# Grouping of key blocks, pieces of the FFN, placement of the projection tiles and loading of the weights in a two-layer transformer kernel

### Which function is being tuned?

```python
def layer0(x):
    xn = layernorm(x)
    a = values(xn) @ w_o.T            # softmax over an axis of one head: all ones
    h = layernorm(xn) * gamma + beta
    z = silu(h @ dequant(fc1) + b1) @ dequant(fc2) + b2   # int32 weights, scale per 128 rows
    return x + a + (xn + 0.5 * z)

def layer1(x):
    xn = layernorm(x)
    q, k, v = split(xn @ w_qkv)       # 16 heads of 64
    p = softmax(causal(q @ k.T / 8))
    a = (p @ v) @ w_proj.T + b_proj
    h = quant_fp8(relu(xn @ w1.T + b1))
    return x + a + quant_f16(h @ quant_fp8(w2).T + b2)
```

### What does the change do?

- A step becomes a group of two key blocks: scores of four banks, and for blocks off the diagonal one exponential over 128 x 2048. The products of a group follow one group later. There is one set of four score banks.
- FFN work and projection tiles are cut into pieces of four matmuls; 8 pieces go ahead of the first group and the others are evened out over the 160 groups, projection tiles included. A projection tile of a finished strip comes after every second FFN tile.
- XO has four buffers instead of two, in the place of the queries of strip 0; loads of x1 and stores of the result go through SyncE's queue.
- wab is gone: tiles of w1 and the projection weights are loaded straight from the float32 input by GpSimd's queue, which casts to bf16, into the same four buffers WR.
- VectorE does the mask and the end of the head pair before the FFN tiles of the group.

The core of the diff:

```diff
+def groups():
+    return [(s, p, k) for s in range(NS) for p in range(NP) for k in range(0, 4 * s + 4, 2)]
+def pieces(kind):
+    return 8 if kind == "f2" else 2
 def plan():
...
+    def pick():
+        nonlocal nf, since
+        while ready and nf >= done_ffn[ready[0]]:
+            s = ready.pop(0)
+            pj.extend(("pj", s, d) for d in range(NCH))
+        if pj and (since >= PJ_GAP or nf == len(ffn)):
+            since = 0
+            return pj.pop(0)
+        if nf < len(ffn):
+            since += 1
+            nf += 1
+            return ffn[nf - 1]
+        return None
...
+    pre = take(PRE)
     for t in range(n):
...
+        if t - 2 in ends:
+            ready.append(ends[t - 2])
+        upto = PRE + ((t + 1) * (total - PRE)) // n
+        per.append(take(upto - given))
+        given = upto
+    post = take(10 ** 6)
...
+PRE = 8
+PJ_GAP = 2
...
-    c.wab = dram("wab", [40 * 128, D], BF16, "Internal")
...
-    c.PT = at("PT", 3072, BF16, RP)
-    c.RR = at("RR", 512, F32, RP + 6 * KB)
-    c.XO = at("XO", 1024, F32, RP + 8 * KB)
+    c.PT = at("PT", 4096, BF16, RP)
+    c.RR = at("RR", 512, F32, RP + 8 * KB)
+    c.XO = at("XO", 2048, F32, RX)
...
 # SyncE
+    def load_x1(k):
+        s, d = divmod(k, NCH)
+        if k >= 4:
+            e.wait_ge(c.sOU[k % 4], 16 * (k // 4))
+        e.dma_start(out=c.XO[:, 512 * (k % 4):512 * (k % 4 + 1)],
+                    in_=c.x1sp[:, 4096 * s + W * d:4096 * s + W * (d + 1)]
+                    ).then_inc(c.sXL[k % 4], 16)
+    def store(k, n):
+        s, d = divmod(k, NCH)
+        e.wait_ge(c.sFE, n + 1)
+        e.dma_start(out=c.out[:, 4096 * s + W * d:4096 * s + W * (d + 1)],
+                    in_=c.XO[:, 512 * (k % 4):512 * (k % 4 + 1)]).then_inc(c.sOU[k % 4], 16)
...
-    e.wait_ge(c.sCast, 16 * 5)
...
+        elif x[0] == "pj":
+            store(k, n)
+            if 2 <= k < 30:
+                load_x1(k + 2)
+            k += 1
...
 # GpSimd
-    for k in range(5):
-        e.dma_start(out=c.wab[1024 * k:1024 * (k + 1), :],
-                    in_=c.wa[1024 * k:1024 * (k + 1), :]).then_inc(c.sCast, 16)
...
+    e.wait_ge(c.sLD, ld(7, 9))
+    def load_a(a):
+        i = a_order[a]
+        e.dma_start(out=c.WR[:, 1024 * (a % 4):1024 * (a % 4 + 1)],
+                    in_=c.wa[128 * i:128 * (i + 1), :]).then_inc(c.sR[a % 4], 16)
+    for a in range(4):
+        load_a(a)
+    na = 4
+    for n, x in enumerate(order):
+        if x[0] != "f2" and na < len(a_order):
+            e.wait_ge(c.sFT, n + 1)
+            load_a(na)
+            na += 1
...
 # TensorE
     def scores(t):
-        s, p, kb = st[t]
-        lo = max(0, 128 * (kb - 4 * s))
-        if t >= 2:
-            e.wait_ge(c.sEX, t - 1)
...
+        s, p, k = gr[t]
+        if t >= 1:
+            e.wait_ge(c.sEX, 2 * t)
+        for b in range(2):
...
     def pv(t):
...
+        e.wait_ge(c.sEX, 2 * t + 2)
+        if k >= 4 * s:
+            e.wait_ge(c.sMK, 4 * u + k - 4 * s + 2)
+        if k == 0 and u >= 1:
+            e.wait_ge(c.sNM, u)
+        for pb, ones in ((4, False), (5, True)):
+            for b in range(2):
...
-    for t in range(len(st)):
+    for t in range(len(gr)):
         scores(t)
+        if t >= 1:
+            pv(t - 1)
         for x in per[t]:
             work(x)
-        if t >= LAG:
-            pv(t - LAG)
...
 # ScalarE
+            if k < 4 * s:
+                e.activation(out=c.PT[:, 2048 * (t % 2):2048 * (t % 2 + 1)], in_=c.PS[:, 0:2048], func=AF.Exp,
+                             scale=0.125, bias=c.NBP[:, p:p + 1]).then_inc(c.sEX, 2)
+            else:
+                for b in range(2):
...
 # VectorE: per group the masks, then the end of the head pair, then
+            for x in per[t]:
+                tile(x)
```

More of the change, by code:

```diff
@@ L32 @@
     "sDQ", "sXB", "sSQ", "sST", "sLA", "sLD", "sHA", "sMT", "sEA", "sED",
-    "sXS", "sW0", "sW1", "sA0", "sA0e", "sC0", "sCX", "sCast",
+    "sXS", "sW0", "sW1", "sA0", "sA0e", "sC0", "sCX",
     "sZL", "sZC", "sZS0", "sZS1", "sWV", "sWQ", "sWK", "sSP0", "sSP1", "sSP2", "sSP3",
@@ L37 @@
     "sSC", "sEX", "sMK", "sPV", "sLR", "sNM",
-    "sXL0", "sXL1", "sXO", "sOU0", "sOU1",
+    "sXL0", "sXL1", "sXL2", "sXL3", "sXO", "sOU0", "sOU1", "sOU2", "sOU3",
 ]
@@ L43 @@
     pass
[L46 to L63, removed]
-def plan():
[L67 to L74, removed]
-    for t in range(n):
[L76 to L87, removed]
@@ L90, in tiles_of, with take @@
-def tiles_of(chunks):
-    return [x for x in chunks if x[0] != "f2" or x[3] == 3]
+def groups():
+    return [(s, p, k) for s in range(NS) for p in range(NP) for k in range(0, 4 * s + 4, 2)]
+def pieces(kind):
+    return 8 if kind == "f2" else 2
+def plan():
+    gr = groups()
+    n = len(gr)
+    ffn = [("f1", s, i) if i < 32 else ("f2", s, i - 32) for s in range(NS) for i in range(40)]
+    done_ffn = {s: 40 * (s + 1) for s in range(NS)}
+    ends = {t: s for t, (s, p, k) in enumerate(gr) if p == NP - 1 and k == 4 * s + 2}
+    total = sum(pieces(x[0]) for x in ffn) + 3 * NCH * 2
+    seq, per = [], []
+    ready, pj = [], []
+    given, nf, since = PRE, 0, 0
+    def pick():
[11 more added lines that the diff above has]
+        return None
+    todo = []
+    order = []
+    def take(k):
+        out = []
+        while k > 0:
+            if not todo:
+                x = pick()
+                if x is None:
+                    break
+                order.append(x)
+                todo.extend(x + (q,) for q in range(pieces(x[0])))
+            out.append(todo.pop(0))
+            k -= 1
+        return out
+    pre = take(PRE)
+    for t in range(n):
+        if t - 2 in ends:
[4 more added lines that the diff above has]
+    post = take(10 ** 6)
+    for s in ready + ([ends[n - 1]] if ends[n - 1] not in ready else []):
+        for d in range(NCH):
+            order.append(("pj", s, d))
+            post += [("pj", s, d, q) for q in range(2)]
+    return gr, pre, per, post, order
@@ L94, in tile_order @@
+PRE = 8
+PJ_GAP = 2
 def tile_order(c):
-    st, pre, per, post = c.plan
-    return tiles_of(pre) + [x for now in per for x in tiles_of(now)] + post
+    return c.plan[4]
 def build_nc():
@@ L192, in build_nc @@
         c.sB = [c.sB0, c.sB1]
-        c.sXL = [c.sXL0, c.sXL1]
-        c.sOU = [c.sOU0, c.sOU1]
+        c.sXL = [c.sXL0, c.sXL1, c.sXL2, c.sXL3]
+        c.sOU = [c.sOU0, c.sOU1, c.sOU2, c.sOU3]
         c.plan = plan()
@@ L299, in sp_program @@
         e.dma_start(out=c.x1sp[:, 4096 * s:4096 * (s + 1)], in_=xs(c, s)).then_inc(c.sSP[s], 16)
-    def load_a(a, i):
-        e.dma_start(out=c.WR[:, 1024 * (a % 4):1024 * (a % 4 + 1)],
-                    in_=c.wab[128 * i:128 * (i + 1), :]).then_inc(c.sR[a % 4], 16)
     def load_b(b):
@@ L308, in load_b @@
                     in_=c.w28[128 * d:128 * (d + 1), :]).then_inc(c.sB[b % 2], 16)
+    def load_x1(k):
[10 more added lines that the diff above has]
+                    in_=c.XO[:, 512 * (k % 4):512 * (k % 4 + 1)]).then_inc(c.sOU[k % 4], 16)
     order = tile_order(c)
-    a_order = [x[2] if x[0] == "f1" else 32 + x[2] for x in order if x[0] != "f2"]
     e.wait_ge(c.sLD, ld(7, 9))
-    e.wait_ge(c.sCast, 16 * 5)
     e.wait_ge(c.sZS[0], 16 * 4)
     e.wait_ge(c.sZS[1], 16 * 4)
[L316 to L320, removed]
-    for n, x in enumerate(order):
+    load_b(0)
+    load_b(1)
+    nb, k = 2, 0
+    first = order.index(("pj", 0, 0)) - 2
+    for n, x in enumerate(order):
+        if n == first:
+            e.wait_ge(c.sNM, 8)
+            for s in range(NS):
+                e.wait_ge(c.sSP[s], 16)
+            for i in range(4):
+                load_x1(i)
         if x[0] == "f2":
@@ L326, in sp_program @@
             nb += 1
[L327 to L331, removed]
+        elif x[0] == "pj":
[3 more added lines that the diff above has]
+            k += 1
+    for i in range(4):
+        e.wait_ge(c.sOU[i], 16 * 8)
 def pool_program(c, e):
@@ L381, in pool_program @@
     load_w(1, c.W2B, c.sWK)
-    e.wait_ge(c.sSC, 1)
     order = tile_order(c)
[L387 to L412, removed]
+    a_order = [x[2] if x[0] == "f1" else 32 + x[2] for x in order if x[0] != "f2"]
+    e.wait_ge(c.sLD, ld(7, 9))
[11 more added lines that the diff above has]
+            na += 1
 def pe_program(c, e):
@@ L537, in pe_program @@
     norm(63)
-    st, pre, per, post = c.plan
+    gr, pre, per, post, order = c.plan
     cnt = {"tile": 0, "a": 0, "b": 0}
@@ L557, in work @@
                     e.wait_ge(c.sFE, n)
-            for g in range(8 * q, 8 * q + 8):
+            for g in range(4 * q, 4 * q + 4):
                 mm = e.matmul(pb, c.BR[:, 4096 * (b % 2) + 128 * g:4096 * (b % 2) + 128 * (g + 1)],
                               c.Y1[:, W * g:W * (g + 1)], start=(g == 0), stop=(g == 31))
-            if q == 3:
+            if q == 7:
                 mm.then_inc(c.sFT, 1)
@@ L566, in work @@
         a = cnt["a"]
[L567 to L570, removed]
+        if q == 0:
```

(106 more changed lines are left out.)

### What did one profiled run look like?

The page is one execution under the profiler, slowest core; times in us unless marked ns, Lnnn a source line. Parts: engine busy times, 40 slices in busy tenths (PEclk is TensorE's granted clock), DMA queues, the critical chain, the costliest instruction groups (busy, mean ns, idle before and its releaser), DMA issues.

```text
span 1829.5 us, 21051 instructions; the slowest of 8 cores (1817.1 to 1829.5 us)
## 1 busy us (share of the span) xinstructions
PE 1514.6 (83%) x7424; PEld 585.0 (32%) x7424; DVE 651.5 (36%) x869; ACT 578.9 (32%) x693; POOL 87.3 (5%) x121
## 2 busy tenths in 40 slices
PE   1568029778889999999999997999969999699993
PEld 0223004333334444333333332333323333233331
DVE  5673014224225449666634113321133211222112
ACT  2653000210210333333234441444414444144440
POOL 0000000220130000000000001000010000100001
PEclk7788559889999999999999997999989999899997
DMA  8647994875875644100033114321152211422103
GB/s 237 186 130 104 119 142 151 243 216 141 264 218 151 184 133 133 58 1 1 1 98 87 46 47 155 93 87 35 47 161 88 86 47 55 152 82 82 47 24 103
DMA packets 58612, 202.80 MB, mean 111 GB/s; under 512 B 7120, under 2 KB 7248, under 8 KB 55376
## 3 DMA queue, kind: packets, MB, share of 16 engines
q1 hardware_dynamic: 47520, 142.73, 26.4%
q0 software_dynamic: 10992, 58.73, 14.6%
HBM read 201.43 MB, written 31.46 MB: 127 GB/s over the span
## 4 chain that ended last, share of the span: by engine, by line
PE 60%; DMA 20%; DVE 7%; issue 4%; ACT 3%; another core or an unknown queue 3%; POOL 2%; SPq 0%; DVEq 0%; ACTq 0%; POOLq 0%
PE PS L572 12%; PE PS L559 12%; PE PS L604 9%; PE PS L478 7%; PE PS L530 6%; DMA ZI<-w2l 5%; PE PS L466 5%; PE PS L587 5%; DMA SC<-fc1s 5%; DMA out<-XO 3%; DMA QI<-fc1q 3%; PE PS L524 3%; DMA XO<-x1sp 2%; ACT RR L738 1%
## 5 line engine op out<-in xcount | busy, mean ns | idle before, releaser
L752 ACT ACTIVATE PT<-PS,NBP 128x1024 bf16<-128x1024 f32 (+1 forms) x320 | 310.4, 984 | 456.5 <-PE PS L587 454.7
L478 PE MATMUL PS<-Y,W2B 128*128 128x512 bf16 x1024 | 232.1, 389 | 90.9 <-DVE X L853 90.7
L466 PE MATMUL PS<-H,W1B 128*128 128x512 bf16 x1024 | 241.4, 398 | 30.7 <-DVE W1B L780 11.3
L572 PE MATMUL PS<-H,WR 128*128 128x512 bf16 x1024 | 254.4, 394 | 7.3 <-DVE XO L968 5.2
L559 PE MATMUL PS<-Y,BR 128*128 128x512 fp8e4 x1024 | 244.0, 381 | 0.4
L666 ACT ACTIVATE Y<-PS,CO 128x512 bf16<-128x512 f32 x128 | 86.8, 688 | 437.5 <-PE PS L466 437.4
L973 DVE TENSOR_SCALAR Y<-PS,CO 128x512 fp8e4<-128x512 f32 x128 | 95.9, 750 | 221.8 <-PE PS L572 221.8
L478 PEld LDWEIGHTS PS<-Y,W2B 128*128 128x128 bf16 x1024 | 101.3, 100 | 220.0 <-issue 106.8
L466 PEld LDWEIGHTS PS<-H,W1B 128*128 128x128 bf16 x1024 | 102.6, 101 | 162.3 <-issue 55.3
L604 PE MATMUL PS<-PT,V 128*64 128x512 bf16 (+3 forms) x640 | 120.8, 373 | 34.0 <-DVE AO L998 31.9
L572 PEld LDWEIGHTS PS<-H,WR 128*128 128x128 bf16 x1024 | 92.5, 100 | 130.5 <-issue 42.2
(11 more groups left out here) (75 smaller groups left out, 974.3 us busy)
## 6 DMA issues: line engine op xcount, KB each, us to landing
WR<-wab SPq DMA_DIRECT2D x160, 256.0 KB, 2.7
QI<-fc1q SPq DMA_DIRECT2D x32, 512.0 KB, 7.2
SC<-fc1s SPq DMA_DIRECT2D x32, 512.0 KB, 9.2
QI<-fc2q SPq DMA_DIRECT2D x32, 512.0 KB, 5.5
SC<-fc2s SPq DMA_DIRECT2D x32, 512.0 KB, 7.3
ZI<-w2l POOLq DMA_DIRECT2D x8, 2048.0 KB, 14.7
BR<-w SPq DMA_DIRECT2D x32, 512.0 KB, 3.3
wab<-wa POOLq DMA_DIRECT2D x5, 2048.0 KB, 73.3
```

What stands on the lines that cost most here:

```text
L466: mm = e.matmul(bank(c, i % 4), c.W1B[:, 1024 * g + 128 * fo:1024 * g + 128 * (fo + 1)], hs(c, s, g, 1), start=(g == 0), stop=(g == NCH - 1))
L478: mm = e.matmul(bank(c, i % 4), c.W2B[:, 1024 * g + 128 * d:1024 * g + 128 * (d + 1)], ys(c, s, g, 1), start=(g == 0), stop=(g == NCH - 1))
L572: mm = e.matmul(pb, c.WR[:, 1024 * (a % 4) + 128 * g:1024 * (a % 4) + 128 * (g + 1)], rhs, start=(g == 0), stop=(g == NCH - 1))
L752: e.activation(out=dst, in_=src, func=AF.Exp, scale=0.125, bias=c.NBP[:, p:p + 1]).then_inc(c.sEX, 1)
```

### How fast was the old version?

| | before |
|---|---|
| time, median of 3 | 1830.04 us (1828.83 to 1831.11) |
| profiled execution | 1831.09 us, span of the slowest core 1829.5 us |
| spans of the 8 cores | 1817.1 to 1829.5 us |
| mean granted clock of the cores | 0.917 to 0.927 |
| TensorE busy | 1514.6 us (83%) |
| VectorE / ScalarE / GpSimd busy | 651.5 / 578.9 / 87.3 us |
| moved by DMA | 202.80 MB; hardware queue 142.73, software queue 58.73 |
| casts into wab | 5 of 2048 KB, 73.3 us each from issue to landing (median) |

### Did it help?

Faster: a run takes 11.2% less time than it did.

The changed kernel takes 1623.45 us (1616.8 to 1638.54, 4 runs) against 1830.57 us; the ratio is 0.8881 with a 95% interval of 0.8816 to 0.8947.

A forecast was written before the change was run, and what follows sets the result against it. Bounds: conversions delayed by casts, projection tiles waiting for two XO buffers, and normalisation waits at head-pair ends. Savings 56 + 57 + 22 + 20 = 155 us gave 1675 us, range 1630 to 1735.

The forecast's parts named there:

- Casts gone: First FFN's j=0 tiles: VectorE's weight conversions wait for transfers late behind the software queue's casts into wab; removal worth about 56 us.
- Blocks of projection tiles: Eight projection tiles per query strip, each waiting for one of two XO buffers; spreading three blocks gives back about 57 us.
- The last block: Last block of projection tiles, at the kernel's end: 48.5 us should become 26 with four buffers, saving 22.
- Ends of head pairs: TensorE waits 34 us in all for the normalisation; FFN pieces put before the next product save 20 us.
- The joined exponential itself frees no time, because TensorE is full: Attention groups: one exponential over two key blocks was given no gain, since TensorE is full between projection blocks.
- The strongest way to slower: Weight loads with cast at 14 us each: a tile every 4 us, 128 tiles lose 170 us, 1845 us; slower 0.04.

### Why the prediction had the direction and most terms right and the sum too small

The kernel became 207 us faster (1623.45 against 1830.57 us) chiefly because the weight casts no longer hold up the start (73 to 82 us) and because the projection tiles no longer stop TensorE (41 to 54 us in three blocks, 20 at the end). A third share, some 40 to 50 us by estimates from the runs, is a better order of TensorE's own matmuls. Two steps of the prediction failed. It put the order of the matmuls at nothing, "because TensorE is full between blocks", and it priced the seven conversions that remain at the start at about 8 us each, where they take about 5.

**Casts gone: forecast 56 us, measured about 73 to 82.** The prediction counted seven weight conversions in the blocked stretch of 112 us, priced them at about 8 us each, by one later wait of 6.5 us and 1.2 us of work (seven at 7.7 us make 54 us, which it rounded to 56), and took the rest of the stretch for the casts' cost. The mechanism was right. With the five casts put back alone, read by nobody, the kernel took 1698.6 us, 75 more; VectorE waits 73.7 us for one scale transfer as in the kernel before (74.6; the 43.52 us on which the prediction rested are the first link of that wait), and the first scores of the last stage come at 909.7 us, where six kernels without the casts have them at 836 on average: 73 us. Against the kernel before (918.7) it is 82, and against the changed kernel's own profile 91; runs of the same start differ by 16 us, so the share is not known more finely. The price was wrong, and it is the term that was mis-sized. Two weight units are in flight, so a conversion does not pay its own transfer after the one ahead: after the change the last six of the stretch came between 181.06 and 205.29 us, 4.8 us apart in the mean, and the stretch, from the end of the same conversion, shrank from 112 to about 34 us.

**Blocks of projection tiles: forecast 57 us, measured 41 to 54.** The prediction held that three blocks of eight tiles waited for stores and loads of x1. With the blocks and two buffers put back, the last stage took 62.4 us more, 54 of it ahead of the last block. About 8 of these belong to the ends of head pairs below, since TensorE's wait there was 20.4 us in that run and 12.3 in the changed kernel. The three blocks also took 103 us there, 13 more than in the kernel before (89), so the old blocks cost nearer 41 than 54 us. Which half of the change did it, the prediction left open. With blocks but four buffers the stage took 24.6 us more, of which again 8 are the longer wait at the ends of head pairs; spread out with two buffers, none beyond the last block. So placing the tiles far apart removes the waits by itself, and four buffers remove part of them. During a block with two buffers the granted clock was 0.75 and TensorE was busy for 22.5 of 41 us; spread, it was 0.96 to 1.00. The lower level is 1.2 GHz, the higher 2.4, and a part of the block's cost is matmuls at the lower one: a projection matmul took 461 ns in the mean with blocks and two buffers, 394 in the changed kernel.

**The last block: forecast 22 us, measured 20** (48.6 to 28.8 us). The cause was half another one, so the size is in part luck. Two buffers instead of four cost only 8.3 to 8.6 us there; the other 11 to 12 us came with the move of loads and stores from GpSimd's queue to SyncE's, but that move was not undone alone, and only about 6 of them are seen in the chain as shorter issuing. The prediction's own figures, eight tiles at 2.5 us and a store of 3, also make 23 us for this block and not the 26 it wrote.

**Ends of head pairs: forecast 20 us, measured 22** (waits of 34.0 against 12.3 us in the traces; no run took this part alone). About 8 of the 22 hang on the spreading of the projection tiles, as said above, and not on the order that the prediction named.

**"The joined exponential itself frees no time, because TensorE is full": half right.** Split into two operations it left the last stage at 777.9 us against 776.5, so ScalarE was indeed free. But "TensorE is full" hid the missing term: a full engine can still do its work in less time. With TensorE's order set back to one key block at a time in 96 groups, the same matmuls kept it busy 32.6 us longer at the same clock, and the stage grew by 28.3 us for 288 more moves between scores, products and FFN: 0.098 us a move. The change makes 481 such moves in the last stage where there were 890 (counted from the programs), so grouping is worth about 409 x 0.098 = 40 us, an estimate that takes all moves at one price. A second reading gives about 42 us: between blocks and at full clock a matmul takes 183.2 ns of TensorE's time in the kernel before and 172.5 in the changed kernel with blocks put back, over 3936 matmuls. And as both have blocks, TensorE's busy time ahead of the last block compares as a whole: 778 us before and 725 in that run (medians of the cores), 53 less, part of which can be the granted clock. Scores use half of the rows of the array, products half of the columns and the FFN all of both. The Trainium skill, page "TensorEngine Tiling (Array Packing)", section "Key Properties", says that changing the tiling mode drains TensorE; the longer busy time here fits that, with the price above, but no run separates a drain from other costs of a move.

The last stage adds up: 54 + 20 + 22 + 40, less the 8 us counted twice, is 128; measured are 127.7. That is closer than the terms are known: with 41 us for the blocks and 50 for the order the same sum is 125. The forecast's 57 + 22 + 20 = 99 lacked the order of the matmuls.

**The strongest way to slower** was a load with cast of 14 us. The new loads landed in 4.9 us in the median, 8.0 at most, and the four weight buffers covered that. The price of that rival was also too high by its own figures: 14 us over four buffers are 3.5 us a tile and not 4, and 128 tiles at 0.8 us more than 2.7 lose about 102 us, which is 1777 us and still faster than the kernel before.

The range failed for two reasons on the same side: a start priced from a serial reading of transfers that overlap, and a term left out because the chain showed no gap.

### What carries over to other kernels?

Price a stretch of waits by how often the waited-for thing comes once the obstacle is gone, not by the length of a single wait when several transfers are in flight. Where an engine is full, look at what the same instructions cost in longer runs of one kind: 0.1 us a move, times 409 moves fewer, was more here than the waits saved at the ends of head pairs (22 us). Work that needs a transfer per tile gained more here from being placed far apart than from more buffers, and a large cast from memory to memory is best kept away from transfers that a conversion waits for. A piece put back into a changed kernel need not cost what it cost in the old one: compare its own length in both before its price is read off.

### What did the runs show of the hardware that had not been expected?

- In the changed kernel with the five casts put back: while the casts of 2048 KB ran on the software queue, the hardware queue got 6.6% of the DMA engines' time and moved 1.13 MB in 82 us, in 308 packets against 332; without the casts it moved 7.46 MB in 36 us.
- A move between matmuls on half the rows, half the columns and the whole array cost 0.098 us in the mean of 288, at a granted clock of 0.99, and is counted as busy time, so it shows in no row of waits.
